# One SiLU activation of 128x1024 for each expert tile instead of two of 128x512

**Profile.** One profiled execution on the slowest core, in us unless ns is written; L12 is line 12 of the kernel. 1 busy time (PEld: TensorE's weight loads), 2 busy tenths in 40 slices (PEclk: granted clock), 3 DMA queues, 4 the chain that ended last, 5 costly groups with the idle time before them and its releaser, 6 DMA issues.

```text
span 1082.6 us, 14706 instructions
## 1 busy us (share of the span) xinstructions
PE 863.3 (80%) x4789; PEld 665.1 (61%) x4789; DVE 882.0 (81%) x926; ACT 639.6 (59%) x1052; POOL 591.1 (55%) x332
## 2 busy tenths in 40 slices
PE   2972769889878897889788987889788977898962
PEld 1650657667656675667666765677566766676751
DVE  5829947887988879887988798887988798869993
ACT  1422236775676755767666567675576766676750
POOL 3622726555547545754556554754575456745870
PEclk9986889999999999999989999999999999999996
DMA  9847054434435432543326343543254333534401
GB/s 315 325 158 250 1 190 120 134 98 108 117 94 138 120 115 78 135 134 107 114 58 175 107 116 94 133 122 113 77 130 141 105 117 70 169 100 135 81 22 19
DMA packets 63033, 133.47 MB, mean 123 GB/s; under 512 B 5680, under 2 KB 38960, under 8 KB 62832
## 3 DMA queue, kind: packets, MB, share of 16 engines
q1 hardware_dynamic: 42544, 103.82, 27.7%
q0 software_dynamic: 19152, 26.59, 14.0%
q10 hardware_dynamic: 1264, 2.12, 0.6%
HBM read 107.33 MB, written 26.08 MB: 123 GB/s over the span
## 4 chain that ended last, share of the span: by engine, by line
PE 25%; DVE 25%; issue 21%; ACT 16%; POOL 3%; DMA 2%; DVEq 0%; ACTq 0%; POOLq 0%
PE ps_up L1198 11%; PE ps_fr L1125 7%; DVE ring L876 6%; ACT L722 5%; DVE ring L886 5%; ACT da L706 4%; DVE xx L829 2%; DVE gd L854 2%; DVE ps_drive L865 2%; PE ps_bc L1170 2%; DMA xg<-xn_scratch,gid 1%; PE ps_fr L1151 1%; PE ps_bc L1151 1%; PE ps_up L1192 1%; POOL y L534 1%
## 5 line engine op out<-in xcount | busy, mean ns | idle before, releaser
L534 POOL TENSOR_TENSOR y<-y,ring 128x1024 f32<-128x1024 f32 x127 | 321.1, 2528 | 262.5 <-DVE ring L886 261.9
L876 DVE TENSOR_TENSOR_SCAN ring<-da,ps_drive 128x1024 f32<-128x1024 f32 x128 | 292.5, 2285 | 42.3 <-issue 18.6
L1198 PEld LDWEIGHTS ps_up<-xgt,w1s 128*128 128x128 f32 x2272 | 285.1, 197 | 24.0 <-issue 16.3
L1198 PE MATMUL ps_up<-xgt,w1s 128*128 128x128 f32 x2272 | 284.5, 280 | 0.0
L1212 PE MATMUL ps_yx<-w,ht 128*128 x1136 | 269.8, 380 | 0.0
L1212 PEld LDWEIGHTS ps_yx<-w,ht 128*128 128x128 f32 x1136 | 205.6, 191 | 26.3 <-issue 2.5
L729 ACT ACTIVATE ht<-ps_up 128x512 f32<-128x512 f32 x142 | 83.0, 589 | 219.7 <-PE ps_up L1198 216.5
L865 DVE TENSOR_TENSOR ps_drive<-u,ps_bb 128x1024 f32<-128x1024 f32 x128 | 156.5, 1223 | 65.0 <-PE ps_bb L1161 64.8
L722 ACT ACT_TABLE_LOAD x141 | 180.9, 1283 | 2.5
L706 ACT ACTIVATE da<-gd,col 128x511 f32<-128x511 f32 x256 | 168.9, 708 | 0.0
L886 DVE TENSOR_TENSOR ring<-ring,ps_bc 128x1024 f32<-128x1024 f32 x128 | 155.8, 1217 | 3.0
(11 more groups left out here) (152 smaller groups left out, 889.8 us busy)
## 6 DMA issues: line engine op xcount, KB each, us to landing
w1s<-in_we SPq DMA_DIRECT2D x71, 1024.0 KB, 5.0
w<-in_we SPq DMA_DIRECT2D x8, 1024.0 KB, 11.8
w<-in_x SPq DMA_DIRECT2D x4, 1024.0 KB, 17.4
xn_scratch<-da SPq DMA_DIRECT2D x8, 512.0 KB, 4.8
xnt_scratch<-xx SPq DMA_DIRECT2D x8, 512.0 KB, 3.4
out<-w POOLq DMA_DIRECT2D x8, 512.0 KB, 4.4
xx<-xnt_scratch SPq DMA_DIRECT2D x8, 512.0 KB, 3.2
xtok<-xn_scratch SPq DMA_DIRECT2D x8, 512.0 KB, 3.9
```

What stands on the lines that cost most here:

```text
L534: pool.tensor_tensor(y[:, :, :], y[:, :, :], ring[:, (i * NU + r) % RING, :, :], ALU.add).then_inc(s_sum, 1)
L876: dve.tensor_tensor_scan(row.rearrange("p k l -> p (k l)"), da[:, g % DECAYS, :, :].rearrange("p k l -> p (k l)"), drive[:, :, :].rearrang ...
L1198: mm = pe.matmul(bank[:, c * P:(c + 1) * P], w1s[:, q, k, at:at + P], xgt[:, k, :], start=False, stop=(c == 3 and k == KD - 1))
```

**Starting point.**

| what | value |
|---|---|
| time, median of 3 runs | 1084.46 us (1082.52 to 1086.14) |
| the profiled execution: its time / its span | 1084.36 us / 1082.6 us |
| DVE busy | 882.0 us (81%) |
| PE busy | 863.3 us (80%) |
| ACT busy | 639.6 us (59%) |
| POOL busy | 591.1 us (55%) |
| granted TensorE clock, mean | 0.949 |
| the chain that ended last | PE 25%, DVE 25%, issue 21%, ACT 16% |

**Reference program.**

```python
x = x + mamba(layernorm(x)) + moe(layernorm(x))
# moe, for the tokens of expert e (D = 256, H = 1024):
h = silu(xt @ we1[e] + be1[e])      # 256 -> 1024
eo = h @ we2[e] + be2[e]            # 1024 -> 256
# mamba, for each of the 16 states:
h = h * exp(dt * A) + dt * B * x ;  y += h * C
```

**Change tried.** The two up banks become one PSUM tensor of 128 x 2 x 512, and `hidden` reads both with one activation, which waits until both are filled. The semaphore `s_hidden` now rises by one for each tile, and TensorE's waits on it are renumbered: the bias matmul of either bank and the transposes into the first bank wait until the whole tile before has been read, and each half of `down` waits for the whole hidden tile.

```diff
@@ -64,7 +64,9 @@
             return ctx.enter_context(nc.semaphore(name))
 
         psum = {n: ctx.enter_context(nc.psum_tensor("ps_" + n, [P, 512], F32))
-                for n in ("up0", "up1", "yx", "bb", "bc", "fr")}
+                for n in ("yx", "bb", "bc", "fr")}
+        both_up = ctx.enter_context(nc.psum_tensor("ps_up", [P, 2, 512], F32))
+        psum["up0"], psum["up1"] = both_up[:, 0, :], both_up[:, 1, :]
         drive = ctx.enter_context(nc.psum_tensor("ps_drive", [P, KD, L], F32))
         psum["tr0"], psum["tr1"] = drive[:, 0, :], drive[:, 1, :]
 
@@ -722,12 +724,11 @@
                     act.activation(scrap[:, n % 4:n % 4 + 1], col[:, 0:1], func).then_inc(s_table, 1)
                     tables[0] += 1
 
-                def hidden(j, h):
-                    act.wait_ge(s_up_ready, j * 2 + h + 1)
-                    if h == 0 and j >= HBUF:
+                def hidden(j):
+                    act.wait_ge(s_up_ready, j * 2 + 2)
+                    if j >= HBUF:
                         act.wait_ge(s_down_ready, j - HBUF + 1)
-                    act.activation(ht[:, j % HBUF, 4 * h:4 * h + 4, :],
-                                   psum[f"up{h}"][:, :].rearrange("p (k c) -> p k c", c=P),
+                    act.activation(ht[:, j % HBUF, :, :], both_up.rearrange("p h (k c) -> p (h k) c", c=P),
                                    ACT.Silu).then_inc(s_hidden, 1)
 
                 def weigh(j):
@@ -751,8 +752,7 @@
                         ln_dt(b + 1)
                     if not (last and i >= STEPS - 2):
                         table_of(ACT.Silu)
-                        for h in range(2):
-                            hidden(s + 1, h)
+                        hidden(s + 1)
                     if i in (0, 1):
                         gate_in(b, i, f + F_G0 + i)
                     if i in (2, 3) and prepare:
@@ -792,8 +792,7 @@
 
                 start_sum(0)
                 copy_x(0)
-                for h in range(2):
-                    hidden(0, h)
+                hidden(0)
                 copy_x(1)
                 table_of(ACT.Exp)
                 act.wait_ge(s_a, 2)
@@ -1173,7 +1172,7 @@
                 def turn_x(j):
                     pe.wait_ge(s_gathered, j * 16 + 16)
                     if positive(j):
-                        pe.wait_ge(s_hidden, j * 2 - 1)
+                        pe.wait_ge(s_hidden, j)
                     for k in range(KD):
                         mm = pe.transpose(tr_x[:, k * P:(k + 1) * P], xg[:, k * P:(k + 1) * P], ident[:, :])
                     mm.then_inc(s_x_turned, 1)
@@ -1187,7 +1186,7 @@
                         pe.wait_ge(s_x_copied, j + 1)
                         pe.wait_ge(s_w1[q], b * (16 * STEPS // WBUF) + 16 * (i // WBUF) + 16)
                     if positive(j):
-                        pe.wait_ge(s_hidden, j * 2 - 1 + h)
+                        pe.wait_ge(s_hidden, j)
                     bank = psum[f"up{h}"]
                     pe.matmul(bank[:, :], bup[:, bass.ds(e, 1), :],
                               sel[:, 4 * h:4 * h + 4].unsqueeze(2).to_broadcast([PARTS, 4, P]),
@@ -1207,7 +1206,7 @@
                             pe.wait_ge(s_w, 16 * E)
                         pe.matmul(yx_y, sel[:, bass.ds(e, 1)].to_broadcast([PARTS, P]), bpart[:, H:BW],
                                   start=True, stop=False)
-                    pe.wait_ge(s_hidden, j * 2 + half + 1)
+                    pe.wait_ge(s_hidden, j + 1)
                     for k in range(half * KH // 2, (half + 1) * KH // 2):
                         mm = pe.matmul(yx_y, ht[:, j % HBUF, k, :], w2[:, bass.ds(e, 1), k, :], start=False, stop=(k == KH - 1))
                     if half == 1:
```

**Estimate beforehand.** The prediction took the expert steps' chain of waits among VectorE, TensorE and ScalarE as the bound: four delays of 0.48 us in eight sequences, 15 us, counted as 12 us on 1084 us. Predicted 1097 us, range 1088 to 1105.

**Effect.** Slower: a run takes 1.1% more time than it did.

| | time, median | runs | ratio to before, 95% interval |
|---|---|---|---|
| before | 1083.49 us (1082.52 to 1086.14) | 4 | |
| after | 1096.21 us (1092.67 to 1098.42) | 4 | 1.011 [1.0076, 1.0144] |

The kernel became 12.7 us slower by the medians; by the ratio in the table that is 1.1%. The execution of the changed kernel that was profiled is the fastest of its four: time 1092.67 us, span 1090.9 us, 8.3 us over the span before. TensorE's mean granted clock does not explain the loss: it was 0.953 to 0.957 in the four executions after, and 0.946 to 0.960 in the 36 executions of the kernel before that were timed beside the experiments.

The account below looks back on a forecast made before the run.

Parts of the forecast that it names:

- ScalarE waits for the last up matmul: Expert steps: ScalarE waits for that matmul in 78 of 142 cases, 216.5 us; the second scan waits for later decays.
- Each tile whose second bank is waited for gets its decays 0.48 us later: ScalarE: both halves now stand behind the last up matmul, so the decays come about 0.48 us later.
- the pair's 1.07 us: Time of two back-to-back 128x512 activations on ScalarE, in the one place where the input had long been there.
- No saving worth having from one instruction instead of two: ScalarE's SiLU: a 128x1024 activation elsewhere took 1.05 us against 1.07 us for two halves, so merging saves almost nothing.
- The chain of waits goes through the activation five times in a sequence: Between 529 and 648 us, one sequence: five passes, four counted, times 0.48 us times eight sequences, is 15 us.
- the four passes that were counted: Passes of the wait chain that go on, by table load and decays, to a scan or the softplus; 0.48 us each.
- The fifth pass: Pass left uncounted: behind it a conv tap of 2.00 us instead of 0.72 holds VectorE longer and hides the delay.
- Some is taken up by waits with a little slack: Across the kernel, waits with only a little slack absorb some of the 15 us, so 12 us were counted.
- The allowance of 3 us: The reduction from 15 us to 12 us, for delays taken up by waits with only a little slack.
- TensorE's later waits cost nothing: Transposes reusing bank 0 come after half a down layer, 1.9 us, against 1.1 us for the activation: no cost.
- The strongest way to no slowdown: Delays vanish in VectorE's other waits, ScalarE's busy time falls from 83.0 to about 76 us, time stays 1084 us; within 0.3%: 0.10.

**Why the kernel became slower, and why the prediction held.**

The main cause: before, the SiLU of the first up bank ran while TensorE still filled the second, and only one 128x512 activation stood between the last up matmul and ScalarE's later work. The change makes ScalarE wait for both banks, so the SiLU of all 1024 columns stands there. The decays that a step's second scan needs are computed behind it and come 0.42 us later, and VectorE waits for them. When the starts of the 128 scans in the two traces are compared, this shows two to five times in each of the eight sequences, as a gap between two scans that is longer by about 0.42 us: 28 such steps, 11.9 us in all, where the medians are 12.7 us apart. Runs show it. With both banks as one tensor and TensorE's coarser waits, but ScalarE's two halves as before, the kernel took 1085.9 us; with only the first half's wait moved to the end of the second bank as well, it took 1098.8 us. With 256 columns read early and 768 left behind the matmul it took 1091.6 us, and the old kernel with one useless half more at that place took 1097.0 us against 1083.3 us.

Point by point, what the prediction said:

- *ScalarE waits for the last up matmul, and what follows in its order feeds the second scan.* Held. In the fourth sequence the time from the ninth scan's start to the tenth's went from 5.11 to 5.53 us, and that from the tenth to the eleventh stayed at 4.72 us.
- *Each tile whose second bank is waited for gets its decays 0.48 us later.* Right in kind, too large in size: it measured 0.42 us. The estimate took the pair's 1.07 us for the wide activation; the wide one takes 1.02 us, and behind the matmul the next instruction begins 0.92 us after its start instead of 0.50 us. "No saving worth having from one instruction instead of two" missed 0.06 us for each tile: with both halves late but separate, the steps were indeed 0.47 to 0.50 us. The Trainium skill, ScalarE: Activation LUTs, section "What ACT_TABLE_LOAD costs", gives an activation with immediate operands as 186 ns + 0.833 ns for each column, with 93 ns of overlap between two in a row. An estimate from these figures is 613 ns for a 512-wide one, 1039 ns for a 1024-wide one and 1132 ns for a pair. The traces have 0.60, 1.02 and 1.07 to 1.09 us, so page and trace agree that one costs less than two, while the measured gain is the smaller.
- *The chain of waits goes through the activation five times in a sequence, and four of them count, so 32 times 0.48 us, 15 us.* The places were the right ones: the second, eighth, tenth and sixteenth scans stand behind the four passes that were counted, in the first, fourth, fifth and eighth step of a sequence. They gave a clean step 8, 5, 8 and 4 times of 8, which is 25 of the 32. At the other seven the gap changed by -1.27 to 0.57 us, and the trace does not show how much of the delay counted there. The fifth pass, behind which a conv tap held VectorE longer, gave a step in the first sequence alone, so it was right to leave it out. Two more steps fell where none was counted.
- *Some is taken up by waits with a little slack: 12 us, 1097 us in all.* The measured time was 1096.2 us. That the number came so close is in part luck. The allowance of 3 us was a guess, and part of it stood for the 0.06 us of each step that was mis-sized: 28 steps of 0.48 us would be 13.4 us, not 11.9 us.
- *TensorE's later waits cost nothing.* Not fully shown. With both banks as one tensor and the coarser waits, but ScalarE's early start kept, the time was 1.0025 of before [1.0001, 1.0049]. There the transposes that reuse the first bank waited for the hidden tile 8 times, 1.9 us in all, though the prediction had them come late enough; in the trace of the change they did so once, 1.2 us. With the banks as one tensor and nothing else it was 0.9999 [0.9974, 1.0025]. Up to half a per cent may be the waits', and this stays open.
- *The strongest way to no slowdown, with ScalarE's busy time down to about 76 us and the delays lost in other waits.* The SiLU's busy time did fall, to 72.5 us, and it bought nothing, because at these places ScalarE was waiting and not working.

The span of the profiled execution grew by only 8.3 us although its regular steps sum to 11.9 us. The difference lies mostly in irregular gaps between scans, which differ from one execution to the next (the section on the hardware has the largest), so the steps and not the spans of two single executions tell what the change does.

**What to carry to other kernels.**

Merging two activations into one saves the overhead of an instruction (here 0.06 us) and gives up the overlap of the first with the producer of the second's input (here 0.48 us). Look at what ended the idle time ahead of the second: if it is the producer, and what comes after in that engine's order feeds the critical engine, keep the parts apart. A busy time that falls while the idle time ahead of it rises by more is a sign of it (here 10.5 us less against 29.9 us more), though not a proof: with TensorE's coarser waits alone that idle time rose by 10.1 us, without a loss of this size. And where an order of work repeats, subtract the starts of the same instruction in two traces: regular steps are the change's, while single lumps can be the execution's.

**What the runs showed of the hardware.**

Ahead of the thirteenth scan of a sequence VectorE does two bf16 casts and a subtraction for `bcnext`. From the first cast's start to the subtraction's end they took 1.58 us in one execution and 4.81 us in another, with the same instructions. VectorE and GpSimd in the kernel before, behind the twelfth scan of the seventh sequence:

```profile
932.50 0.87 DVE L839 CAST bcnext<-sp 32x512 bf16<-32x512 f32 x2
933.40 0.68 DVE L841 TENSOR_TENSOR bcnext<-sp,bcnext 32x512 bf16<-32x512 f32 x1
934.11 1.23 DVE L865 TENSOR_TENSOR ps_drive<-u,ps_bb 128x1024 f32<-128x1024 f32 x1
```

```profile
933.56 1.98 POOL L523 DMA_INDIRECT out<-yo,sid  x1 [2.49 <-ACT yo L737]
935.00 2.93 POOL L534 TENSOR_TENSOR y<-y,ring 128x1024 f32<-128x1024 f32 x1
```

The same in the kernel with both banks as one tensor and TensorE's coarser waits, but ScalarE's two halves as before:

```profile
933.50 4.10 DVE L841 CAST bcnext<-sp 32x512 bf16<-32x512 f32 x2
937.63 0.68 DVE L843 TENSOR_TENSOR bcnext<-sp,bcnext 32x512 bf16<-32x512 f32 x1
938.35 1.23 DVE L867 TENSOR_TENSOR ps_drive<-u,ps_bb 128x1024 f32<-128x1024 f32 x1
```

```profile
932.90 2.01 POOL L525 DMA_INDIRECT out<-yo,sid  x1 [2.14 <-DVE ring L888]
934.39 2.92 POOL L536 TENSOR_TENSOR y<-y,ring 128x1024 f32<-128x1024 f32 x1
```

The second of these two casts, in the timeline from 933.93 us on:

```profile
933.95 3.65 DVE L841 CAST bcnext<-sp 32x512 bf16<-32x512 f32 x1
```

Before, casts and subtraction were over at 934.08 us and GpSimd's addition began at 935.00 us. In the other execution the addition began 0.89 us after the first cast and ended at 937.31 us, and the second cast, which takes 0.42 us elsewhere, ended only at 937.60 us: 3.2 us were lost on VectorE. The loss can also fall on the subtraction. In the fourth sequence the kernel before had

```profile
583.66 4.02 DVE L841 TENSOR_TENSOR bcnext<-sp,bcnext 32x512 bf16<-32x512 f32 x1
```

```profile
584.23 2.90 POOL L534 TENSOR_TENSOR y<-y,ring 128x1024 f32<-128x1024 f32 x1
```

and the changed kernel, where the subtraction was over before the addition began,

```profile
588.06 0.74 DVE L840 TENSOR_TENSOR bcnext<-sp,bcnext 32x512 bf16<-32x512 f32 x1
```

```profile
589.14 2.90 POOL L536 TENSOR_TENSOR y<-y,ring 128x1024 f32<-128x1024 f32 x1
```

The Trainium skill, SBUF — State Buffer, section "Who interferes with whom", says that a VectorE cast can run in a two-port mode, that in this mode it contends with GpSimd for a shared pair of ports, and that whichever issues first keeps the pair for its whole instruction while the other is blocked. The trace agrees in that the long cast ended 0.3 us behind the addition. On the order it does not: by the recorded starts the long cast began 0.44 us before the addition, and yet it was the one that waited. GpSimd's own records overlap there (the scatter until 934.91 us, the addition from 934.39 us), so the trace leaves open which was first. No run here varied this meeting by itself, so its cause stays argued from the traces.

What the meeting costs is shown. From the second to the seventh sequence these three instructions took -1.05, 0.00, -3.37, -0.64, -0.62 and +3.23 us, after less before, and the time from the twelfth scan to the thirteenth changed by -1.05, +0.02, -3.36, -0.64, -0.61 and +3.23 us. One such lump can be as large as seven or eight steps of the change, and the two largest are also the largest irregular gaps between the two traces.
